# A decoder layer on one core: products of ones at the start, the first maxima's transpose one chunk earlier, three score tiles ahead of a wait

**Trace summary.** How to read it: one execution, slowest core, us unless ns; L and a number is a source line. 1 busy time by engine, 2 the same in 40 slices (tenths; PEclk the granted TensorE clock), 3 DMA queues, 4 the chain that set the end, 5 groups by cost and what they waited for, 6 DMA issues and landing times.

```text
span 1208.6 us, 18959 instructions
## 1 busy us (share of the span) xinstructions
PE 1153.4 (95%) x6476; PEld 590.3 (49%) x6476; DVE 1046.1 (87%) x1974; ACT 862.6 (71%) x1898; POOL 296.2 (25%) x403
## 2 busy tenths in 40 slices
PE   6989999999999999999999999998799999999995
PEld 4544333333333333333333333334467778767775
DVE  4688799999999999999999999746699899998875
ACT  4322588888888888888888888746578778777852
POOL 2224010110111011011101000013665446545421
PEclk9999899999999999999999999979999999999998
DMA  4777112750331233033124000112211121000001
GB/s 168 241 233 244 54 33 37 148 115 9 63 59 29 40 60 56 12 63 59 32 38 68 7 7 11 38 33 85 79 38 48 41 71 51 20 18 18 2 17 36
DMA packets 45920, 74.99 MB, mean 62 GB/s; under 512 B 10112, under 2 KB 23808, under 8 KB 45824
## 3 DMA queue, kind: packets, MB, share of 16 engines
q0 software_dynamic: 9648, 27.27, 13.1%
q1 hardware_dynamic: 36176, 46.50, 12.7%
HBM read 47.53 MB, written 25.69 MB: 61 GB/s over the span
## 4 chain that ended last, share of the span: by engine, by line
PE 82%; DVE 5%; ACT 4%; issue 4%; POOL 2%; DMA 1%; SPq 1%; DVEq 0%; ACTq 0%; POOLq 0%
PE ps L1382 21%; PE ps L1369 21%; PE ps L1227 15%; PE ps L1264 10%; PE ps L1549 4%; PE ps L1469 3%; PE ps L1534 2%; PE ps L1478 2%; ACT prob L630 2%; ACT ot L681 1%; PE ps L1488 1%; DVE xhat L1120 1%; DVE maxes L857 1%; PE ps L1412 1%; DMA Ks<-qk_scratch 1%
## 5 line engine op out<-in xcount | busy, mean ns | idle before, releaser
L864 DVE TENSOR_REDUCE maxes<-ps 128x1 f32<-128x512 f32 x968 | 607.3, 683 | 36.3 <-PE ps L1264 19.0
L630 ACT ACTIVATE prob<-ps 128x512 f32<-128x512 f32 x1024 | 531.9, 604 | 134.3 <-PE ps L1369 133.1
L1369 PE MATMUL ps<-Qs,Ks 50*128 50x512 f32 x1024 | 381.9, 455 | 9.9 <-ACT prob L630 5.3
L1369 PEld LDWEIGHTS ps<-Qs,Ks 50*128 50x128 f32 x1024 | 170.1, 186 | 324.1 <-ACT prob L630 307.8
L1264 PE MATMUL ps<-Ks,Qs 48*128 48x512 f32 x1024 | 319.3, 430 | 2.7 <-DVE maxes L857 2.6
L1382 PE MATMUL ps<-prob,V_all 128*32 128x512 f32 x2048 | 276.3, 612 | 0.8 <-ACT prob L630 0.8
L1264 PEld LDWEIGHTS ps<-Ks,Qs 48*128 48x128 f32 x1024 | 167.1, 186 | 45.2 <-DVE maxes L857 16.2
L340 POOL DMA_DIRECT2D Qs<-qk_scratch x90 | 44.4, 500 | 469.2 <-PE ps L1382 469.0
L702 ACT ACTIVATE pe_<-ps,nmx 128x64 f32<-128x64 f32 x512 | 109.3, 365 | 7.3 <-DVE nmx L1039 7.3
L549 POOL TENSOR_TENSOR pe_<-pe_,rsum 128x512 f32<-128x512 f32 x64 | 66.6, 1050 | 51.9 <-DVE rsum L1056 51.9
L1549 PE MATMUL ps<-t_p,fT 128*128 128x256 f32 x512 | 77.8, 295 | 0.0
(11 more groups left out here) (115 smaller groups left out, 1241.0 us busy)
## 6 DMA issues: line engine op xcount, KB each, us to landing
qk_scratch<-parts SPq DMA_DIRECT2D x32, 512.0 KB, 5.4
Qs<-qk_scratch POOLq DMA_DIRECT2D x90, 128.0 KB, 5.3
Ks<-qk_scratch POOLq DMA_DIRECT2D x90, 128.0 KB, 7.6
o_scratch<-ot SPq DMA_DIRECT2D x128, 32.0 KB
on_raw<-o_scratch SPq DMA_DIRECT2D x8, 512.0 KB
r_raw<-r_scratch SPq DMA_DIRECT2D x16, 256.0 KB
x_in<-in_x SPq DMA_DIRECT2D x8, 512.0 KB, 4.0
out<-xo SPq DMA_DIRECT2D x8, 512.0 KB, 2.8
```

What stands on the lines that cost most here:

```text
L630: act.activation(prob[:, U % 2, j // 2, j % 2, :], ps[:, n % ST_BANKS, :], ACT.Exp).then_inc(exp_done, 1)
L864: dve.tensor_reduce(maxes[:, qc, j * BLK + blk, half:half + 1], ps[:, MAX_BANK["tile", t], :], AX.X, ALU.max).then_inc(max_reduced, 1)
L1369: pe.matmul(ps[:, n % ST_BANKS, :], stack(Ks[g], j, ROWS, slice(kb * P, (kb + 1) * P)), stack(Qs[g], j, ROWS, slice(qc * CH, (qc + 1) * CH ...
```

**Old kernel.**

| | before |
|---|---|
| time, median of 3 runs | 1205.69 us |
| the profiled execution's own time | 1210.68 us |
| its span in the profile | 1208.6 us |
| TensorE matmul (PE) busy | 1153.4 us, 95% of the span |
| VectorE (DVE) busy | 1046.1 us, 87% |
| ScalarE (ACT) busy | 862.6 us, 71% |
| PE's share of the chain that ended last | 82% |
| granted TensorE clock, mean of the span | 0.986 |

**Reference program.**

```python
x = x + self_attention(layernorm(x))          # 16 heads of 16, softmax / sqrt(256), 1024 keys
x = x + cross_attention(layernorm(x), ctx)    # 16 heads, 64 context tokens for each sequence
x = x + ffn(layernorm(x))                     # 256 -> 1024 -> 256, ternary weights, gelu, layernorm

def attn_ref(x, W_qkv, b_qkv, W_out, b_out):
    q, k, v = split(x @ W_qkv + b_qkv, 3)
    energy = einsum('bqhe,bkhe->bqhk', q, k)
    attn = softmax(energy, axis=-1) / sqrt(E)
    return einsum('bihv,bvhd->bihd', attn, v) @ W_out + b_out
```

**Modification.** 28 matrix products of the constant `ones` are issued on TensorE into bank 7 before it waits for the weights and for the first normalised rows. The transpose of the first maxima moves from the middle of the eighth chunk to the end of the seventh; ScalarE's copy and SyncE's writes of it move to the head of the eighth chunk, and the eighth chunk's first product with the values' weights waits for that copy, since it uses the same bank. The first three score tiles of the second stage are issued ahead of the wait for the last remainders and maxima, the fourth behind it.

```diff
+WARM_UP = 28
@@ SyncE
-                    if c == NCH - 1 and m == 1:
-                        m_rows(0, 0, 0)
...
             for c in range(2, NCH):
+                if c == NCH - 1:
+                    m_rows(0, 0, 0)
                 phase_a(c)
@@ ScalarE
             for c in range(NCH):
+                if c == NCH - 1:
+                    m_copy(0)
                 part1(c, 0)
                 if c + 1 < NCH:
                     xT_copy(c + 1, (c + 1) % 2)
                 part1(c, 1)
-                if c == NCH - 1:
-                    m_copy(0)
                 part1(c, 2)
@@ TensorE, a_v
                 pe.wait_ge(v_copied, 2 * c + half)
+                if c == NCH - 1 and half == 0:
+                    pe.wait_ge(m_copied, 1)
@@ TensorE, phase_a
                 a_qk(c, 1, par)
-                if c == NCH - 1:
-                    pe.wait_ge(v_copied, 2 * NCH)
-                    pe.wait_ge(m_split, 1)
-                    pe.transpose(ps[:, 2, 0:P], msp[:], ident[:]).then_inc(m_transposed, 1)
                 pair(4)
...
                 pair(6)
-
+                if c == NCH - 2:
+                    pe.wait_ge(v_copied, 2 * (NCH - 1))
+                    pe.wait_ge(m_split, 1)
+                    pe.transpose(ps[:, 2, 0:P], msp[:], ident[:]).then_inc(m_transposed, 1)
+
+            pe.wait_ge(const_set, 1)
+            for n in range(WARM_UP):
+                pe.matmul(ps[:, 7, 0:P], ones[:], ones[:], start=True, stop=True)
             pe.wait_ge(a_weights, 16 * 4)
             pe.wait_ge(const_set, 4)
             a_transpose(0)
@@ TensorE, ahead of the second stage
+            pe.wait_ge(v_copied, 2 * NCH)
+            for k in range(3):
+                scores(0, k)
             pe.wait_ge(parts_ready, 4 * NCH)
             pe.wait_ge(max_reduced, EARLY_TILES)
-            for k in range(4):
-                scores(0, k)
+            scores(0, 3)
             for U in range(GROUPS * UNITS):
```

**Effect.** The edit saved 0.53% of the run time.

Over 18 runs each, the median is 1204.73 us (1199.69 to 1209.64) against 1212.14 us (1201.82 to 1215.44) before; the ratio is 0.9947, 95% interval 0.9929 to 0.9966. That is 0.53% faster, or 6.4 us of the 1205.69 us shown ahead of the prediction; the 18 runs of before have a higher median than its first three. The ratio is taken over all runs; the two medians alone are 7.4 us apart, the two means 5.7 us.

The account below looks back on a forecast made before the run. TensorE was taken to bound the kernel at both the start and the join. The sum was 1205.7 - 1.6 (start) - 3.0 (join) + 0.4 (wait for the copy) = 1201.5 us, range 1197.5 to 1206 us.

Parts of the forecast that it names:

- The likelier band: Whole kernel: a time within 0.5% of the kernel before, given a chance of 0.65.
- The start, forecast 1.6 us: First chunks: products of ones end TensorE's half speed before the first transposes; net gain 1.6 us after their delay.
- The savings: Start: transposes 0.9 us, eight passes 1.9 us and next four some 0.7 us faster, about 3.4 us.
- 4 to 7 us of slow work: Start: slow state lasting this long under the products, which then end at 11.2 to 12.7 us.
- All passed on, since the chain stays on TensorE: After the start: the whole 3.4 us saving reaches the end, as the chain of waits stays on TensorE.
- The join, forecast 3.0 us: Join: exponentials start about 2 us earlier, second unit's values near 134.5 us instead of 137.54 us, 3.0 us saved.
- a gap of some 1.3 us: Join: TensorE's remaining wait behind three score tiles, claimed too short to slow it, as similar earlier gaps did not.
- The eighth chunk's wait for the copy, forecast 0.4 us: Eighth chunk: waiting for the copy of the maxima gives back about 0.4 us.
- The rival: Start: weight loads pace narrow passes, 0.19 us fast, 0.38 us slow; start loses 3 us, about 1206 us; no separate chance.

Follow-up runs that it names:

- the second set of runs: The unaltered changed kernel timed again beside other runs of the kernel before: ratio 0.9958 (0.9932 to 0.9985).
- the start alone: The kernel before with only the 28 products of ones added at the start, the join as before: ratio 1.0016, mean 1211.2 us.
- the join alone: The changed kernel without the 28 products, its moved maxima transpose and score tiles kept: ratio 0.9978 against the kernel before, mean 1207.4 us.

**Why the prediction was right in its sum and where its steps failed.**

The prediction said 1201.5 us from 1205.7, a gain of 4.2 us, in a range of 1197.5 to 1206; measured were 1204.73 us and a ratio of 0.9947, a gain of 6.4 us. The direction and the range held. The likelier band, a change within 0.5%, was missed narrowly, as the gain is 0.53%; the interval, 0.34 to 0.71%, covers both bands, and the second set of runs gave 0.42%. The sum came out near in part by luck: it passed on a start that alone gained nothing, and it left out the falls of the clock elsewhere.

**The main cause of the gain** is less TensorE time at half clock. The changed kernel's mean granted clock over 30 runs is 0.9872, that of before over 53 runs 0.9835. At the 0.89 us for each 0.001 that all runs show, this is 3.3 us of the 5.4 us between the two means. The remaining 2.1 us is there at equal mean clock. It is in part the start (1.3 us at equal mean clock for the products alone), and the start too is a gain of clock: the slow stretch before the first transposes of the second chunk reads 1.00 in the granted clock, so the mean doesn't count it. That the clock carries the difference is shown, by the line through 137 runs and at the start by the traces; which part of the change makes the later falls rarer is not.

**The start, forecast 1.6 us: mis-sized, and the mechanism right.** The prediction said that TensorE ran at half its later speed to 17.9 us, that products of ones would bring it up before the first transposes, and that these products would end at 11.2 to 12.7 us. They ended at 11.2 us, the eight passes of the first chunk took 1.99 us instead of 3.78 us, and the second chunk's transposes began at 18.20 us instead of 20.50 us: 2.3 us. The savings were about 3.4 us, as forecast; mis-sized was what the products cost by delaying the first transposes, 1.05 us where 1.2 to 2.7 us were allowed for. That range went with 4 to 7 us of slow work, for which the prediction gave no row; the products ended where its 4 us put them. The Trainium skill, on the page "TensorE: Matmul & The Clock Gate", in Part 1 on the HAM clock gate, says that the throttled clock is the default state and that activity releases it; the trace agrees, as the transposes took 1.04 us behind the products and 1.94 us without them.

**"All passed on, since the chain stays on TensorE": this step failed.** The products at the start alone made the kernel no faster (ratio 1.0016, 0.9993 to 1.004; 1.0006 in the means without one run at a clock of 0.937), though they brought the second chunk forward by 1.9 us in that run's trace. What took the gain back, for the most part, was a fall of the clock at TensorE's wait for the stacks of keys at the fifth chunk, which the prediction didn't consider: in four of the five traces with an early start and this wait left open, the eight passes behind it took 3.55 to 3.78 us instead of 1.99 us, and in neither trace of the old start. With 12 more products of ones in that wait, and nothing else changed, the passes took 1.89 us, the mean clock rose from 0.9817 to 0.9871 and the ratio became 0.9955. The fall itself costs 1.6 to 2.9 us, by the time from these passes to the end of the last remainder in traces of the changed kernel with 28 and with 23 products; the means of the two kernels are 4.8 us apart, so 2 us or more went with falls elsewhere that no trace locates. The length of the load that ends the wait may take a part too: it began 2.6 us sooner in the changed kernel, but took 8.2 to 10.4 us in five traces with the early start and 7.9 and 8.9 us in two without. The waits themselves don't tell fall from no fall: 3.27 us passed without one, 2.79 us did not.

**The join, forecast 3.0 us: right in both traces of the changed kernel, by a reason that was half right.** From the last remainder to the second unit's products with the values it is 7.53 us before and 4.34 us changed, 3.2 us. The prediction said that a gap of some 1.3 us wouldn't slow the engine, since gaps like it earlier did not. In the trace with the products at the start and the gap at the join filled, the clock fell behind one such earlier gap, of 1.42 us, while the kernel before stayed fast behind a gap of the same length at the same place. At the join the gap was 1.61 us, and with the start taken out of the change the clock fell behind a gap of 1.60 us; the stretch then took 6.10 us. So 1.4 us come from the order (earlier exponentials), read from two traces with the clock down, and 1.8 us only where the clock stays up, which was so in two of four. The old order with the gap filled with products of ones still fell to half speed 3 us later in its one trace, so the length of the gap alone doesn't decide; yet in the runs that filling made the start alone 3.4 us faster (1207.8 against 1211.2 us) at a mean clock of 0.9862 instead of 0.9817, so with it the clock was down for less of the time, somewhere.

**The eighth chunk's wait for the copy, forecast 0.4 us:** 0.45 us.

**Not in the sum at all:** falls of the clock elsewhere. The trace of before lost 5.6 us against the changed one between 796 and 810 us, in untouched code. In the 53 runs of before with a clock on record it ran from 0.977 to 0.991, which is 12 us by the line, in a range of 1202 to 1218 us. The median of three on which the forecast stood was 6 us lower than that of 18.

**The rival was wrong:** narrow passes paced by their weight loads were to end near 16.5 us. The 56 passes took 8.72 us, 0.156 us each on average, slow and fast ones together, and 24 such passes at full clock in another kernel took 2.84 us, 0.12 us each, where the rival had 0.19 us.

**What stays open.** The gain that doesn't need the later clock is 2.3 + 1.4 - 0.45 = 3.3 us by the traces and 2.1 us, uncertain by some 0.6 us, by the line through all runs. The difference is not explained: by the line the start alone is worth 1.3 us, not 2.3 us, and the join alone nothing, not 1.0 us, both uncertain by about 1 us. The start alone was timed in one set of runs only, none of them at a clock above 0.986, and was not repeated. The two parts alone (1.0016 and 0.9978) don't add up to the whole (0.9947 and 0.9958). It fits that with both parts in place the clock stayed up at the join in both traces of the change, while with either alone it fell; but with 23 products instead of 28 it fell too. Whether the change makes a fall at the join rarer by the order, by the moment at which the join comes, or by chance was not tried.

**What to carry to other kernels.**

Work brought forward on TensorE can be lost at the next wait: ask of each later wait whether the clock survives it, and fill it if it may not (28 products at the start gained nothing measurable by themselves, and 12 more in the wait behind them made the kernel 0.45% faster than before). When runs of one kernel spread by 1%, compare the mean granted clock of many runs beside their times, since one pair of traces can show nearly twice the real gain, as 11.0 us against 6.4 us here.

**What the runs showed of the hardware.**

The first slow stretch doesn't show in the granted clock: it reads 1.00 from 0 to 20 us in the windows of the kernel before, where the passes take twice their later time.

```profile
0.00:20.00 20.00, 9.29 (x26) 6.54 (x27) 7.75 (x30) 10.46 (x8) 5.67 (x15) 1.00 0.39 128
```

Later slow stretches do show. In the same windows of the same kernel (the columns are the stretch and its length, busy time of PE, PEld, DVE, ACT and POOL, the granted clock, the DMA share and GB/s), the join reads:

```profile
130.00:140.00 10.00, 9.60 (x42) 4.71 (x42) 5.35 (x10) 6.71 (x14) 0.00 (x0) 0.66 0.23 87
```

Here 0.66 is a mixture: TensorE was at its lower level, 1.2 GHz, from about 131 to 137 us (0.5) and at 2.4 GHz for the rest. I had not expected that the same wait, in the same code, would bring the clock down in one run and not in another: the changed kernel had it both ways at the fifth chunk, with 1.99 us behind a wait of 2.30 us and 3.55 us behind one of 3.94 us. The wait's own length also differs from run to run, since the loads of the keys take 7.9 to 10.4 us in the chains of these traces.
